# Delta chunk order, value projections and scaled residual moved in a four-layer kernel

## The chip, the cores and the metric

The kernel runs on one core of one Trainium2 chip. The metric is the device time of one execution in microseconds; the median of the runs counts.

## The reference, cut to what matters

The input is 8 sequences of 512 tokens with 512 channels, in float32. Four layers follow each other, each as `x = x + layernorm(layer(layernorm(x)))`: a gated delta-rule attention (6 heads of 64), a ternary feed-forward layer, a rotary softmax attention (16 heads of 32, causal, with its own RMS norm and residual), and a feed-forward layer with 4-bit weights. The change touches the first and the third:

```python
def step(S, inputs):                       # delta attention, per token
    q_t, k_t, v_t, g_t, b_t = inputs
    S = S * jnp.exp(g_t)[..., None, None]
    u = b_t[..., None] * (v_t - jnp.einsum('bhk,bhkv->bhv', k_t, S))
    S = S + jnp.einsum('bhk,bhv->bhkv', k_t, u)
    return (S, jnp.einsum('bhk,bhkv->bhv', q_t * scale, S))
...
scores = jnp.einsum('bshd,bthd->bhst', q, k) / jnp.sqrt(32.)   # rotary attention
probs = jax.nn.softmax(jnp.where(causal, scores, -jnp.inf), axis=-1)
out = jnp.einsum('bhst,bthd->bshd', probs, v).reshape(B, S, KEY_DIM)
return out @ wo + bo + residual
```

## The kernel before, in words

The four layers run as four stages one after the other. Within a stage, each engine (TensorE, VectorE, ScalarE, GpSimd, SyncE) has its own list of instructions in an order written out by hand, and waits on semaphore counters of the others. A wait stops everything behind it on its engine. Each stage walks over the 8 sequences, one trip a sequence; a trip also prepares parts of the next sequence and finishes parts of the one before.

**Delta stage** (`delta_attention`). A sequence is 4 chunks of 128 tokens. First the triangular system of each chunk and head is inverted for all chunks together; then a loop goes over the chunks c, because the state S of a chunk is needed by the next. In that loop TensorE issues, in order: `state_products` (keys and queries times S), `first_products` (key-key and query-key products of the next sequence, head pairs 0 and 1), `turn_values` (values and keys of the next sequence transposed), `solve`, `last_products` (pair 2), `outputs` (first the new state's part, then the chunk's output) and `differences` (L623 and L624, the decay exponents of the next sequence's chunk c+1). `differences` writes the banks that the transposed values and keys stand in, so it waits for `vn_ready` and `kd_ready`, and for the decay rows `rg` from GpSimd. VectorE issues in that loop:

```python
right_side(i, c, par)          # L1291, L1295: what solve needs
decay_state(i, c, par)         # L1298
lower_blocks(nxt, c)           # L1224: 6 operations, pair 2 behind its own wait
new_state(i, c)                # L1303, waits for the first part of outputs
output(i, c)                   # L1307, waits for the second part
scaled_values(nxt, c)          # L1246 -> vn
scaled_keys(nxt, c)            # L1250 -> kd
attention_blocks(nxt, c)       # L1224, 6 operations
```

At c = 0 `key_decay` stands ahead of the scaled values and `post_add` (the sequence before, added to x) behind the attention blocks; at c = 1 `normalise` (the input of the sequence after the next) stands there. `square_sum` ends a chunk. TensorE's `state_products` of the next chunk wait for the new state and for the output.

**Rotary stage** (`rope_attention`). A trip projects the queries and two of four value tiles, transposes keys and queries, and then goes over 8 head pairs with 4 steps each. A step's scores (TensorE, L1960 and L1963) go to VectorE, which takes their maxima (L2220); after four steps `shifts` (L2224, L2226) writes the negated maxima into the query stacks, `turn_maxima` transposes them, and ScalarE copies them (`qm_ready`). The scores of the first two pairs run ahead, in the lead; two sets of banks take turns there, so the scores of a step wait for the maxima two steps before. The value tiles 2 and 3 are projected inside the lead behind the steps in `V_LEAD` (12 matmuls each, L1916 to L1918), and VectorE copies each out after the maxima of the next step (L2213). Then the loop over the pairs j issues, per step, the scores of pair j+2, `shifted` (the transposed scores with the maxima taken off, L1985 and L1988, to ScalarE's exponential), and after the pair `weigh` (L2003, L2006). VectorE takes in each of the 24 steps, behind the maxima, one item of a list: 8 items of the layer's closing norm of the sequence before, 4 `residual` items (L2283: x normalised, for this layer's own residual), 9 items of the next sequence's opening norm. GpSimd adds the output bias to each residual (L2153). After the loop VectorE cuts the low parts of the next sequence's transposed input (L231), takes the reciprocal of the denominators (L2297), and alternates between scaling this sequence's outputs (L2232) and the next one's keys (L2194 to L2209), for which GpSimd makes the even products (L2141) from the sequence's bias-added projection. TensorE projects next key tiles meanwhile and spreads the denominators (L2016), for which it waits for the reciprocal.

## Time and profile before

| | |
|---|---|
| median of 3 runs | 3655.13 us (3654.89 to 3669.61) |
| the profiled execution's own time | 3663.52 us |
| its span | 3661.5 us |
| mean granted clock of TensorE | 0.916 of full speed |
| busy: TensorE, VectorE, ScalarE, GpSimd | 86%, 58%, 31%, 25% of the span |
| delta stage, about | 96 to 1300 us |
| rotary stage, about | 1950 to 2900 us |

Times in the rows are microseconds from the start of the span, unless marked ns. "[1.67 <-DVE da_kd L1250]" behind an instruction says that its engine sat idle for 1.67 us before it, and what it was released by. PE is TensorE, DVE VectorE, ACT ScalarE, POOL GpSimd. Consecutive equal instructions of an engine are merged in a timeline ("x6").

### The profile page before, as it was taken

The page shows a single profiled execution, that of the slowest core. Times are in us where ns is not written, and L with a number is a line of the kernel's source. Part 1 is how long each engine was busy: PE and PEld are TensorE (multiplying, and loading weights), DVE is VectorE, ACT ScalarE, POOL GpSimd, SP SyncE. Part 2 cuts the span into 40 slices and gives each one's busy share as a digit, 9 for nine tenths or more (in the row PEclk, how much of TensorE's full clock was granted, in tenths as well). Part 3 has the DMA queues.
Part 4 walks back from the last instruction along what each step waited for, and adds up shares of the span by engine and source line. Part 5 has one row for each costly group of instructions (what it writes and reads, how often), then busy time and mean ns, then how long its engine had stood idle before and what let it go on. Part 6 is the DMA issues. An engine that isn't in the chain of part 4 may idle for free. (4 is left out here: it accounts for less than half of the span.)

```text
span 3661.5 us, 70723 instructions
## 1 busy us (share of the span) xinstructions
PE 3142.4 (86%) x28567; PEld 1791.7 (49%) x28608; DVE 2140.9 (58%) x4148; ACT 1131.5 (31%) x2102; POOL 924.7 (25%) x716
## 2 busy tenths in 40 slices
PE   4799999899998726999996888888888689999998
PEld 2567767677676602444443434444444234444443
DVE  4555645656545268888887666766677563233322
ACT  3134232332331133333332344333433232122221
POOL 0111211312112014677772111111111051111111
PEclk9899889999898557999998999999999799999999
DMA  2000110101000033000000000000000140000000
GB/s 86 13 13 2 36 36 3 36 2 36 24 2 25 24 126 115 1 0 0 0 1 21 1 2 1 1 1 1 1 1 1 31 113 12 11 11 11 11 12 23
DMA packets 40853, 78.02 MB, mean 21 GB/s; under 512 B 4104, under 2 KB 8968, under 8 KB 40584
## 3 DMA queue, kind: packets, MB, share of 16 engines
q1 hardware_dynamic: 40584, 74.06, 6.3%
q8 instruction: 215, 3.52, 0.4%
q14 instruction: 54, 0.44, 0.0%
HBM read 57.27 MB, written 16.78 MB: 20 GB/s over the span
## 5 line engine op out<-in xcount | busy, mean ns | idle before, releaser
L2608 DVE SCALAR_TENSOR_TENSOR fp_h<-fp_up,fp_silu 128x512 f32<-128x512 f32 x88 | 60.8, 691 | 397.0 <-PE fp_up L2491 201.4
L2109 ACT ACTIVATE ra_prob<-ra_t 128x512 f32<-128x512 f32 (+3 forms) x512 | 196.7, 438 | 163.4 <-PE ra_t L1988 159.5
L2220 DVE TENSOR_REDUCE ra_mx<-ra_s 128x1 f32<-128x128 f32 x448 | 194.2, 475 | 86.4 <-PE ra_s L1963 82.6
L2564 POOL TENSOR_TENSOR fp_h_lo<-fp_h,fp_h_hi 128x512 f16<-128x512 f32 x88 | 107.8, 1224 | 517.4 <-ACT fp_h_hi L2540 517.4
L1186 DVE SCALAR_TENSOR_TENSOR da_acc<-da_b,da_taps,da_acc 128x511 f32<-128x511 f32 (+2 forms) x216 | 160.3, 744 | 113.4 <-ACT da_acc L905 107.7
L1609 PE MATMUL tf_y<-tf_w,tf_h_lo 128*128 128x512 bf16 x512 | 194.6, 380 | 12.9 <-DVE tf_h_lo L1731 11.6
L1608 PE MATMUL tf_y<-tf_w,tf_h_hi 128*128 128x512 bf16 x472 | 179.8, 381 | 24.0 <-DVE tf_h_lo L1731 23.9
L1686 POOL TENSOR_TENSOR tf_sq<-tf_h 128x512 f32<-128x512 f32 x120 | 178.2, 1485 | 84.3 <-DVE tf_h L1726 83.1
L1629 PE MATMUL tf_z<-tf_xT_hi,tf_w 128*128 128x512 f16 x512 | 195.9, 383 | 1.4 <-DVE tf_xT_lo L231 1.4
L1630 PE MATMUL tf_z<-tf_xT_lo,tf_w 128*128 128x512 f16 x512 | 195.6, 382 | 0.0
L1691 POOL TENSOR_TENSOR tf_total<-tf_total,tf_sq 128x512 f32<-128x512 f32 x120 | 170.2, 1418 | 9.4
L1726 DVE TENSOR_TENSOR tf_h<-tf_relu 128x512 f32<-128x512 f32 x128 | 136.5, 1067 | 52.9 <-ACT tf_relu L1657 49.9
L1657 ACT ACTIVATE tf_relu<-tf_z 128x512 f32<-128x512 f32 x128 | 76.4, 597 | 292.2 <-PE tf_z L1630 278.2
L2003 PE MATMUL ra_at<-ra_prob,ra_val 128*32 128x512 f32 (+3 forms) x1024 | 165.1, 468 | 0.0
L2006 PE MATMUL ra_den<-ra_prob,ra_tally 128*32 128x512 f32 (+3 forms) x1024 | 165.1, 468 | 0.0
L1960 PE MATMUL ra_s<-ra_kT,ra_qT 64*128 64x128 f16 x448 | 76.3, 337 | 95.3 <-DVE ra_mx L2220 89.7
L2489 PE MATMUL fp_gate<-fp_xT_hi,fp_w_hi 128*128 128x512 f16 x352 | 136.6, 388 | 19.9 <-ACT fp_silu L2536 15.6
L700 PE MATMUL da_b<-da_X,da_PB 64*64 64x32 f32 x2304 | 149.5, 228 | 0.2
L702 PE MATMUL da_b<-da_PB,da_X 64*64 64x32 f32 x2304 | 149.0, 228 | 0.0
L1916 PE MATMUL ra_t<-rw_w_hi,ra_xT_hi 128*128 128x512 f16 x384 | 145.8, 380 | 1.5 <-DVE ra_xT_lo L231 1.4
L1917 PE MATMUL ra_t<-rw_w_lo,ra_xT_hi 128*128 128x512 f16 x384 | 145.5, 379 | 0.0
L1918 PE MATMUL ra_t<-rw_w_hi,ra_xT_lo 128*128 128x512 f16 x384 | 145.5, 379 | 0.0
(387 smaller groups left out, 8204.7 us busy)
## 6 DMA issues: line engine op xcount, KB each, us to landing
fp_words<-fp_words SPq DMA_DIRECT2D x33, 256.0 KB
da_x_in<-x SPq DMA_DIRECT2D x8, 1024.0 KB, 5.5
da_x_res<-x SPq DMA_DIRECT2D x8, 1024.0 KB, 5.5
mixed<-da_x_res SPq DMA_DIRECT2D x8, 1024.0 KB, 4.3
io_x<-mixed SPq DMA_DIRECT2D x8, 1024.0 KB, 13.5
out<-io_x SPq DMA_DIRECT2D x8, 1024.0 KB, 4.3
fp_scl<-fp_scales SPq DMA_DIRECT2D x33, 128.0 KB
tq_stage<-W_fc_T SPq DMA_DIRECT2D x16, 256.0 KB, 5.2
```

What stands on the lines that cost most here:

```text
L700: pe.matmul(bank[r, q * 32:(q + 1) * 32], PB[r, g, q, :], sides(X[:, m:m + 1, :], n, 1)[r, 0], start=True, stop=True)
L1186: dve.scalar_tensor_tensor(out=ac, in0=B[bank][:, 0:T - back], scalar=taps[:, n, TAPS - 1 - back:TAPS - back], in1=ac, op0=ALU.mult, op1=A ...
L1608: pe.matmul(y_ps[t][:, :], hh[:, n % 2, tok], w2[:, n, :], start=(n == 0), stop=False)
L1609: mm = pe.matmul(y_ps[t][:, :], hl[:, n % 2, tok], w2[:, n, :], start=False, stop=(n == HC0 - 1))
L1629: pe.matmul(z_ps[n % 2][:, :], w1[:, k, hid], ln.hi[:, k, :], start=(k == 0), stop=False)
L1630: mm = pe.matmul(z_ps[n % 2][:, :], w1[:, k, hid], ln.lo[:, k, :], start=False, stop=(k == KC - 1))
L1686: pool.tensor_tensor(total[:, :] if n == 0 else sq[:, :], h[:, n % 2, :], h[:, n % 2, :], ALU.mult).then_inc(ev["sq_ready"].sem, 1)
L1691: pool.tensor_tensor(total[:, :], total[:, :], sq[:, :], ALU.add).then_inc(ev["total_ready"].sem, 1)
L2003: pe.matmul(at_ps[a_ * HD:(a_ + 1) * HD, k * P:T], val[:, k, 2 * j + e, :], wedge(j, e, k), start=(k == 0), stop=(k == TT - 1))
L2006: mm = pe.matmul(den_ps[b * HD:(b + 1) * HD, k * P:T], tally[:, g, :], wedge(j, e, k), start=(g == 0 and k == 0), stop=(g == QUADS - 1 and ...
L2109: act.activation(wedge(j, e, k), t_ps[step(j, k, e) % RING][:, k * P:T], ACT.Exp, scale=SCORE_SCALE).then_inc(ev["exp_done"].sem, 1)
L2220: dve.reduce_max(mx[:, j % 2, t, e:e + 1], banks[e][:, 0:(t + 1) * P], AX).then_inc(ev["mx_ready"].sem, 1)
```

## The change

In the delta stage the scaled values move between the two parts of the lower blocks, and the scaled keys ahead of the output; `key_decay` goes with them. A wait for the right side's completion is added, because the scaled values overwrite the values that it has read. In the rotary stage the value projections in the lead move from behind steps 2 and 5 to behind steps 4 and 7, the first maxima are turned behind step 6 instead of behind the lead, and the four residuals move from the main loop's list to behind the low cuts. As the next sequence's norm has by then overwritten the means, they are copied at the start of the trip (`mean1`); GpSimd takes the next norm's root ahead of the bias adds.

```diff
-            def lower_blocks(i, c):
+            def lower_blocks(i, c, pairs):
                 wait(dve, ev["e_ready"], i, 2 * c + 2)
-                wait(dve, ev["kk_ready"], i, 2 * c + 1)
-                for u in range(NG):
-                    if u == NG - 1:
-                        wait(dve, ev["kk_ready"], i, 2 * c + 2)
+                wait(dve, ev["kk_ready"], i, 2 * c + (2 if NG - 1 in pairs else 1))
+                for u in pairs:
                     ins = scaled_pair(NL, ncj, c, u, 1)
-                ins.then_inc(ev["nl_ready"].sem, 1)
+                if NG - 1 in pairs:
+                    ins.then_inc(ev["nl_ready"].sem, 1)
...
-                        lower_blocks(nxt, c)
+                        lower_blocks(nxt, c, range(NG - 1))
+                        if c == 0:
+                            key_decay(nxt, chain)
+                        wait(dve, ev["rhs_ready"], i, c + 1)
+                        scaled_values(nxt, c)
+                        lower_blocks(nxt, c, (NG - 1,))
                     if c + 1 < TT:
                         new_state(i, c)
+                    if not last:
+                        scaled_keys(nxt, c)
                     output(i, c)
                     if not last:
-                        if c == 0:
-                            key_decay(nxt, chain)
-                        scaled_values(nxt, c)
-                        scaled_keys(nxt, c)
                         attention_blocks(nxt, c)
...
-V_FIRST, V_LEAD = 2, (1, 4)
+V_FIRST, V_LEAD = 2, (3, 6)
+TURN_FIRST = 5
...
-                turn_maxima(i, 0)
+                        if j * TT + t == TURN_FIRST:
+                            turn_maxima(i, 0)
                 wait(pe, ev["v_ready"], i)
...
                 pool.tensor_tensor(rs1[:, :], ve1[:, :], half[:, :], ALU.pow).then_inc(ev["rs1_ready"].sem, 1)
+                if not last:
+                    ln.rstd(pool, i + 1)
                 for t in range(TT):
                     wait(pool, ev["ln_out"], i, t + 1)
                     pool.tensor_tensor(res[:, t, :], res[:, t, :], bo[:, :], ALU.add).then_inc(ev["res_ready"].sem, 1)
                 if not last:
-                    ln.rstd(pool, i + 1)
                     wait(pool, ev["nm_turned"], i)
...
                 dve.tensor_scalar(ve1[:, :], ln.mv[:, :, 1], LN_EPS, None, ALU.add).then_inc(ev["root_ready"].sem, 1)
+                dve.tensor_copy(mean1[:, :], ln.mv[:, :, 0]).then_inc(ev["root_ready"].sem, 1)
...
-                wait(dve, ev["rs1_ready"], i)
-
                 def residual(t):
-                    dve.tensor_scalar(res[:, t, :], x_tile(x_sb, i, t), ln.mv[:, t, 0:1], rs1[:, t:t + 1],
+                    dve.tensor_scalar(res[:, t, :], x_tile(x_sb, i, t), mean1[:, t:t + 1], rs1[:, t:t + 1],
                                       ALU.subtract, ALU.mult).then_inc(ev["ln_out"].sem, 1)
-                between = behind[TT + 1:] + [lambda t=t: residual(t) for t in range(TT)] + ([] if last else ln.steps(dve, i + 1))
+                between = behind[TT + 1:] + ([] if last else ln.steps(dve, i + 1))
...
                 if not last:
                     ln.cut_lo(dve, i + 1)
+                wait(dve, ev["rs1_ready"], i)
+                for t in range(TT):
+                    residual(t)
                 wait(dve, ev["o_ready"], i)
                 dve.reciprocal(recip[:, :], den_ps[:, :]).then_inc(ev["recip_ready"].sem, 1)
```

## Rows read from the trace of the kernel before

**Rows 1.** Busy time by engine in one stretch; columns PE, PEld, DVE, ACT, POOL, clock, DMA
```profile
96.00:1300.00 1204.00, 1077.97 (x15168) 818.86 (x15169) 646.42 (x1511) 344.27 (x610) 224.45 (x149) 0.88 0.06 19
```
**Rows 2.** Source view of L623, releasers: idle us in total, times
```profile
DVE da_kd L1250: 46.0, 24
```
**Rows 3.** Timeline of TensorE, sequence 3: start, us, engine, line, operation
```profile
672.35 0.32 PE L623 MATMUL da_b<-da_future,const_ident 128*128 128x384 bf16 x1 [1.98 <-DVE da_kd L1250]
...
685.17 0.32 PE L623 MATMUL da_b<-da_future,const_ident 128*128 128x384 bf16 x1 [1.67 <-DVE da_kd L1250]
```
**Rows 4.** Timeline of VectorE, sequence 3, chunk 1 and what follows
```profile
681.55 0.60 DVE L1224 SCALAR_TENSOR_TENSOR da_NL<-da_E,da_ncj,da_b 128x128 f32<-128x128 f32 x2 [1.35 <-PE da_b L631]
...
683.54 0.56 DVE L1307 TENSOR_TENSOR da_o<-da_decayed,da_qs 128x384 f32<-128x384 f32 x1 [1.11 <-PE da_qs L757]
684.01 0.55 DVE L1246 TENSOR_TENSOR da_vn<-da_b,da_nk 128x384 f32<-128x384 f32 x1
...
684.94 1.63 DVE L1224 SCALAR_TENSOR_TENSOR da_AT<-da_E,da_cj,da_b 128x128 f32<-128x128 f32 x6
...
689.94 0.54 DVE L1291 TENSOR_TENSOR da_decayed<-da_recur,da_eg 128x384 f32<-128x384 f32 x1
```
**Rows 5.** Timeline of VectorE, first operations of right sides in other chunks
```profile
247.45 0.56 DVE L1291 TENSOR_TENSOR da_decayed<-da_recur,da_eg 128x384 f32<-128x384 f32 x1 [0.51 <-PE da_qs L731]
...
377.78 0.56 DVE L1291 TENSOR_TENSOR da_decayed<-da_recur,da_eg 128x384 f32<-128x384 f32 x1 [0.53 <-PE da_qs L731]
...
401.80 0.56 DVE L1291 TENSOR_TENSOR da_decayed<-da_recur,da_eg 128x384 f32<-128x384 f32 x1 [1.44 <-PE da_qs L731]
...
1129.05 0.56 DVE L1291 TENSOR_TENSOR da_decayed<-da_recur,da_eg 128x384 f32<-128x384 f32 x1 [1.44 <-PE da_qs L731]
```
**Rows 6.** Timeline of TensorE, transposes that open the trip behind sequence 3
```profile
711.88 0.33 PE L219 MATMUL da_b<-const_ident,da_ln_x 128*128 128x128 f32 x1 [0.67 <-DVE da_vn L1246]
...
713.89 0.66 PE L219 MATMUL da_b<-const_ident,da_ln_x 128*128 128x128 f32 x4 [0.89 <-DVE da_AT L1224]
```
**Rows 7.** Timeline of TensorE, rotary stage, lead of sequence 2 and first loop scores
```profile
2218.79 0.23 PE L1960 MATMUL ra_s<-ra_kT,ra_qT 64*128 64x128 f16 x2 [0.79 <-DVE ra_mx L2220]
...
2219.06 0.39 PE L1916 MATMUL ra_t<-rw_w_hi,ra_xT_hi 128*128 128x512 f16 x1
...
2225.72 0.23 PE L1960 MATMUL ra_s<-ra_kT,ra_qT 64*128 64x128 f16 x2 [1.89 <-DVE ra_mx L2220]
```
**Rows 8.** Tile view of the maxima: ns of one, min/median/max, first and last start
```profile
L2220 DVE TENSOR_REDUCE ra_mx<-ra_s x448: 272/483/693, 1975.6 to 2855.8; 128x1 f32<-128x128 f32 x43, 128x1 f32<-128x384 f32 x43, 128x1 f32<-128x512 f32 x32, 128x1 f32<-128x256 f32 x32
```
**Rows 9.** Tile view of the residual
```profile
L2283 DVE TENSOR_SCALAR ra_res<-io_x,ra_ln_mv,ra_rs x32: 529/539/933, 1987.9 to 2836.3; 128x512 f32 x24, 128x512 f32<-128x512 f32 x8
L2153 POOL TENSOR_TENSOR ra_res<-ra_res,ra_bo x32: 1262/1267/1285, 1988.5 to 2836.9; 128x512 f32<-128x512 f32 x32
```
**Rows 10.** Tile view of the maxima, second operation of the shifts
```profile
L2226 DVE SCALAR_TENSOR_TENSOR ra_q_st<-ra_mx,ra_q_st x64: 195/196/1273, 1982.0 to 2856.7; 128x8 f16<-128x8 f32 x64
```
**Rows 11.** Timelines of VectorE and, last row, GpSimd behind the loop of sequence 2
```profile
2283.15 0.68 DVE L231 TENSOR_TENSOR ra_xT_lo<-ra_s,ra_xT_hi 128x512 f16<-128x512 f32 x1
2284.67 3.36 DVE L2297 RECIPROCAL ra_recip<-ra_den 128x512 f32<-128x512 f32 x1 [0.84 <-PE ra_den L2006]
...
2290.86 0.69 DVE L2232 TENSOR_TENSOR ra_k_st<-ra_k_st,ra_s 128x512 f32<-128x512 f32 x1 [1.82 <-PE ra_s L2016]
...
2292.32 0.42 DVE L2205 TENSOR_TENSOR ra_rot<-ra_prob 128x256 f32<-128x256 f32 x1
...
2288.65 0.96 POOL L2141 TENSOR_TENSOR ra_prob<-ra_prob,ra_table 128x256 f32<-128x256 f32 x1 [17.69 <-DVE ra_prob L2194]
```
**Rows 12.** Windows over two of the seven chunk loops; clock behind the POOL column
```profile
362.00:411.00 49.00, 40.18 (x381) 30.54 (x382) 35.37 (x96) 9.60 (x16) 9.17 (x8) 0.93 0.19 66
...
511.00:567.00 56.00, 47.95 (x376) 36.48 (x377) 35.43 (x96) 8.38 (x14) 9.62 (x8) 0.76 0.17 58
```
**Rows 13.** Timeline of GpSimd, decay rows in chunk 1 of sequence 3
```profile
675.20 2.29 POOL L1063 TENSOR_TENSOR da_rg<-da_mats,da_g 128x768 f32<-128x768 f32 x1 [3.33 <-PE da_b L624]
```

More of the change, by code:

```diff
@@ L1325, in begin @@
                 for c in range(TT):
-                    lower_blocks(0, c)
+                    lower_blocks(0, c, range(NG))
                     attention_blocks(0, c)
@@ L1848, in rope_attention @@
         res = s.sb("res", [P, TT, D], F32)
-        ve1, rs1 = s.sb("ve1", [P, TT], F32), s.sb("rs1", [P, TT], F32)
+        ve1, rs1, mean1 = s.sb("ve1", [P, TT], F32), s.sb("rs1", [P, TT], F32), s.sb("mean1", [P, TT], F32)
         t_ps = [s.ps(f"t{k}") for k in range(RING)]
@@ L1861, in rope_attention @@
                         proj_done=NKQ, qb_ready=NKQ, a_ready=NKQ, b_ready=NKQ, rot_ready=NKQ, hi_ready=NKQ, lo_ready=NKQ,
[L1862 removed]
+                        v_done=TT, v_ready=TT, root_ready=2, rs1_ready=1, ln_out=TT, res_ready=TT, slots_set=2,
                         stack_turned=2 * SC, kT_ready=SC, qT_ready=SC, score_ready=STEPS, mx_ready=STEPS, nm_hi=PAIRS, nm_ready=PAIRS,
```

1 line of the change is left out of this document (removed).

## The prediction

> **What bounds the kernel now.** I first read the busy times of the delta stage, 96 to 1300 us: TensorE 1078 of 1204 us, VectorE 646 [rows 1]. So time is to be had only from waits of TensorE, or from VectorE work that such waits hang on. Next I read who waits at the lines that the diff moves work around. The first matmul of the decay differences (L623) has lost 46.0 us in 24 waits, all to the scaled keys (L1250) [rows 2]. Of these, 21 belong to the seven trips that prepare a next sequence: seven first gaps (chunk 0 to 1) at 1.89 to 1.98 us, and fourteen at 1.67 [rows 3]. The three others are in the prologue, which keeps its order.
>
> The timeline of one gap (sequence 3, chunk 1) shows why. VectorE waits 1.35 us for the third pair of key products, makes the new state, waits 1.11 us for the outputs, adds them at 683.54, and only then does scaled values (684.01) and scaled keys, while TensorE has nothing left before the differences at 685.17. Behind them stand the six attention blocks (684.94), the next input's normalisation and the next right side (689.94) [rows 4].
>
> **The delta chunks.** Nothing is added but the order: values go into the 1.35 us wait, keys into the 1.11 us wait. They take 0.93 us together (684.01 to 684.94 [rows 4]), under half a microsecond each, so both waits cover them. The added wait for the right side's end is for an instruction of VectorE's own that ends some 2 us earlier, and the second part of the lower blocks waits for the same products as now. Queued behind both on VectorE is the new state, and behind that TensorE's next state products; if the values' cover were gone, the cost is at most 0.47 us per chunk.
>
> What TensorE gains is its wait at L623, as its queue holds nothing else for VectorE there. What VectorE gains is those 0.93 us less between output and next right side (in the first gap the key decay goes too, a small operation that I leave out). The next right side moves by the smaller of TensorE's gain and VectorE's gain plus the idle time that VectorE has in front of it.
> - First gaps: TensorE 1.89 to 1.98, VectorE 0.93 and at least 0.53 idle (377.8 us [rows 5]): 1.46 to 1.89 each, 11.9 in seven.
> - Second gaps: two have no idle, as at 689.94 [rows 4], and get 0.93; five have some, 0.51 in the first and 1.44 in the last [rows 5], and get 1.45 to 1.67: 10.0.
> - Third gaps: VectorE waits 1.44 us at least (401.8 us [rows 5]), so TensorE's full 1.67: 11.7.
> - Last chunk: the next trip's transposes wait 0.67 us for the values and 0.89 for the attention blocks [rows 6]. The attention blocks come 0.93 earlier, and the row expansion, the last cut and the output scales hang on them: 0.93 times seven, 6.5.
> Sum 40.1 us. What is late next: VectorE in the second gap, TensorE's own differences and state products elsewhere. Bounds: 26 us if VectorE sets all 28 gaps (0.93 each), 48 if all of TensorE's waits go (37 at L623, 1.56 times seven behind the loops), without the clock.
>
> **The rope lead.** Now the first value projection stands behind the second score step. VectorE has its maxima of steps 1 and 2 done and waits, until the projection's twelve matmuls let the third step through; TensorE then waits 0.79 us at step 5. The second projection takes from 2219.06 to about 2221.8, and the first scores of the main loop wait 1.89 us for the last maximum, until 2225.72 [rows 7]. I lay the new order out with the same durations (the two maxima of a step between 0.40 and 1.28 us, one taking 272 to 693 ns and the second overlapping the first [rows 8]; a value copy 0.6, estimated from the widest maximum; a projection 2.75; by estimate 0.14 from maximum to score and 0.4 back). Steps 1 to 4 run without idle, to 2217.8; VectorE then waits for the first projection (2215.9 to 2218.7) until 2219.0; step 6 and the transposed maxima follow at once; step 7 waits for maximum 5 until 2219.6; the second projection holds step 8 until 2222.5. Its maxima end at 2224.2, the value copy that TensorE awaits ends at 2224.8, and the main loop starts at 2224.9: 0.8 us earlier. Times eight: 6.4. Turning the first maxima earlier costs nothing, since their shifts are ready at 2218.1, before TensorE gets there, and gains nothing by itself, as in the old order they are turned ahead of that last wait too. Bounds: 0 (what the lead gains is waited for in the loop) and 1.9, the whole wait.
>
> **The residual.** Of its four steps per sequence in the main loop, some are stretched: 539 ns in the middle, 933 at most, and GpSimd adds the bias in 1267 ns each beside them [rows 9]. One maximum shift per sequence takes 1273 ns instead of 196 [rows 10], as it starts with the fourth bias add. Most of it hides in the time that a score needs to come back and behind the weighing at the end of a head pair; I put the gain at 0.3 us, near the low end, and eight times that at 2.4. Bounds 0 and 1.6 per sequence (1.08 for the shift, 0.39 for the longest residual, less for one more).
>
> Behind the loop the four residuals stand between the last low cut and the reciprocal. That reciprocal now waits 0.84 us for the last denominators [rows 11]. Four residuals at about 0.5 us make it about 1.1 us late if nothing disturbs them. What covers it: TensorE projects two key tiles in the meantime, and VectorE waits 1.82 us for the first spread denominators [rows 11], so up to some 1.7 us is free. The bias adds go with it: four of 1.27 us and the slot fill now stand on GpSimd ahead of the next sequence's first even products, which today start at 2288.65. By my layout these end near 2292, where the first rotation needs them (2292.32) [rows 11]. The cost is between nothing and 2.8 us a sequence, if residuals and bias adds take strict turns: the first residual takes 0.54, each of the three others would wait out a bias add of 1.27 and need some 0.35 of its own (my estimate), 5.4 us from 2283.8; the reciprocal would start near 2289.2, 4.5 late, less 1.7 covered. I take 0.5, near the low end, since four residuals queued without a gap may go through ahead of GpSimd. Times seven (the last sequence has a long idle there): 3.5 us lost. The copied means are one small operation per sequence in idle time: nothing.
>
> The rows show stretched residuals beside bias adds [rows 9]. The Trainium skill, "SBUF — State Buffer", section "Who interferes with whom", says that a tensor-scalar operation in a two-port mode and a GpSimd instruction hold a shared port pair for their whole length, and the other one blocks fully. By that rule the turns above could be strict, a result of its own, weighed below as the third rival; the trace agrees in so far as 0.93 us is far more than 0.54.
>
> **Sum.** 40.1 + 6.4 + 2.4 - 3.5 = 45.4 us. The profiled execution took 3663.52 us (span 3661.5 and 2.0 around it), so 3618.1; it lies 8.4 above the median of 3655.13, from which the same gain gives 3609.7. I say 3610.
>
> **The rivals.** About 0.5%, 18 us, is what a measurement of this kernel can tell from no change.
> 1. *The clock goes along.* The chunk loops show the granted clock between its two levels of 1.2 and 2.4 GHz: 0.93 in the loop that took 49 us, 0.76 in the one that took 56 [rows 12]; that is 41 us per unit of clock and loop. If shorter waits hold all seven near 0.93 instead of about 0.85, the middle of the two, seven loops (287 us per unit) give 23 us more: 3587. For it: fewer idle spots; against: the same order of work gave both of today's clocks.
> 2. *VectorE becomes the bound* in all gaps: delta 26 instead of 40.1, so 3624. For it: the second gap has it already; against: the idle time in the third gaps.
> 3. *Strict turns in the tail*: 2.8 times seven, 19.6 instead of 3.5, so 3626. For it: the stretched residuals; against: the middle of 539 ns, so at least half of them are hardly stretched.
> 4. *Slower: the clock falls in the chunk loops.* The wait removed ahead of the differences partly comes back ahead of the solve, in one piece (in the second gaps without idle VectorE moves by 0.93 and TensorE by 1.67, so 0.7 us of it). If that puts the loops at the low level, at 41 us per unit and loop the gain is gone once the seven loops' mean falls from 0.85 to 0.69; at 0.65 the time is 3655 - 45.4 + 57, 3667. For it: 0.76 in one loop today; against: TensorE's total idle time falls.
> 5. *The change moves the wait only*: the differences start early, and what follows waits for something else, such as GpSimd's decay rows, which start only when the differences before them are done. Only the rope's 5 us stay: 3650. Against: the rows made from 675.20 on end at 677.5 [rows 13], 6 us before the differences that need them can start.
>
> **How the numbers follow.** Forecast 0.52; rivals 0.12, 0.10, 0.07, 0.09, 0.10. Faster by over 0.5% are the forecast and rivals 1 to 3: 0.81. Within 0.5%: 0.10. Slower: 0.09. The range leaves out rivals 4 and 5 and the far half of the first: 3578 to 3640. The likeliest case by itself spans 3598 to 3624 (delta 31 to 48, rope 0 to 9).
>
> **What would show it.** Right: L623 no longer waits for L1250 in the trips (46.0 falls to the prologue's 9); the idle time ahead of the outputs (L1307) falls from 1.11 to some 0.6; the second gaps have no idle ahead of the right side; the chunk loops are 5 to 6 us shorter each. In the rope stage the wait of 1.89 us falls below 1.2, no shift takes 1.27 us, and the reciprocal starts 1 to 2 us behind the low cut without a TensorE wait at the spread. Wrong: L623 waits for another releaser, the loops' granted clock falls, or TensorE waits at the spread for the reciprocal by more than 1 us.

## The result, and where the time went

The changed kernel takes 3656.0 us (median of 20 runs, 3638.4 to 3666.6) against 3668.7 us for the kernel before in the same session (20 runs, 3654.9 to 3690.1). The ratio is 0.9958, with a 95% interval of 0.9943 to 0.9973, which is 10 to 21 us faster. The forecast was 45 us of gain and 3610 us, with a range that ended at 3640: the sign came out, the size did not. (The forecast started from a median of three runs; from this one the same gain leads to 3623 us, still 33 below what was measured.) The profiled execution of the changed kernel took 3645.8 us, 17.7 less than the one that the forecast was made from; it lies 10 us below the median of its kernel, that one 5. All sums below are between these two executions.

Whole-kernel rows of the page of the changed kernel (span, busy time of each engine, and the queue that loads instructions: packets, MB, share):

```profile
span 3643.8 us, 70818 instructions
PE 3140.2 (86%) x28608; PEld 1789.9 (49%) x28608; DVE 2150.4 (59%) x4156; ACT 1129.9 (31%) x2102; POOL 922.9 (25%) x716
...
q14 instruction: 81, 0.66, 0.1%
```

The delta stage over the same part of the program as [rows 1], now 23 us shorter (columns PE, PEld, DVE, ACT, POOL, clock, DMA), and the releaser at L623 that answers to [rows 2] (scaled keys: idle us, times):

```profile
96.00:1277.00 1181.00, 1070.84 (x15169) 820.98 (x15170) 653.43 (x1506) 342.79 (x610) 217.03 (x149) 0.88 0.06 20
...
  DVE da_kd L1249: 10.8, 3
```

36.7 us of waiting at L623 are gone, in all 21 places where they were expected to go. The three waits that stay are the prologue's, 10.8 us instead of 9.3: the lower blocks there wait for all three head pairs ahead of their first operation now. The granted clock of the stage is 0.88, as before. So the wait was removed, and yet not the time. Where it went is seen when the start of every right side (L1295 before, L1294 after) is read from VectorE's timeline and the distances are summed over the seven sequences that prepare a next one. This table is worked out from those starts, one execution each. The first block has the old delta order, the second the new one, the third the new one with work added or moved (see the experiments). A gap 0-1 is the time from chunk 0's right side to chunk 1's; the last column is from a sequence's last right side to the next sequence's first:

```
us, seven sequences     gap 0-1  gap 1-2  gap 2-3   three gaps   behind them
before                    93.5     93.7     93.9       281.1        731.2
before_shift              96.2     88.8     89.9       274.9        731.5
rope_only                 92.3     88.3     90.8       271.4        737.8
lead_only                 95.7     90.0     97.4       283.1        743.0
before_fill               94.6     99.2     92.3       286.2        729.7

after                     82.6     97.4     82.9       262.8        721.2
delta_only                82.8     93.6     81.3       257.7        730.5
after_early               85.0     93.3     79.7       258.0        726.1

delta_fill                82.9     79.4     70.8       233.1        735.1
fill_pad                  87.4     81.3     76.1       244.8        733.5
after_fill                87.5     81.2     72.3       241.0        730.5
delta_spread              82.0     84.6     72.5       239.0        725.3
best_all                  90.0     82.2     77.6       249.8        731.4
best_all_spread           83.1     77.7     70.0       230.8        726.7
```

First and third gaps gained 10.9 and 11.0 us, as forecast (11.9 and 11.7). The second gaps lost 3.7 where 10.0 of gain were forecast. Two executions of one delta order can lie 5 to 8 us apart in a column, but the second gaps of the new order are above 93 in all three executions, and those of the old one (without added work) between 88.3 and 93.7. The reader sees why in one of them, sequence 3 (counted from 0), chunk 1. Timeline of TensorE and VectorE of the changed kernel (start, us, engine, line, operation, idle time before and its releaser):

```profile
674.70 1.51 PE L742 MATMUL da_recur<-da_rhs,da_X 64*64 64x64 f32 x12 [2.44 <-DVE da_rhs L1294]
...
669.00 3.46 DVE L281 TENSOR_TENSOR da_x_res<-da_x_res,da_ln_x 128x512 f32<-128x512 f32 x4
...
673.88 0.56 DVE L1294 TENSOR_TENSOR da_rhs<-da_vn,da_decayed 128x384 f32<-128x384 f32 x1
...
682.46 0.55 DVE L1306 TENSOR_TENSOR da_o<-da_decayed,da_qs 128x384 f32<-128x384 f32 x1 [1.92 <-PE da_qs L757]
682.93 1.63 DVE L1224 SCALAR_TENSOR_TENSOR da_AT<-da_E,da_cj,da_b 128x128 f32<-128x128 f32 x6
684.49 3.06 DVE L196 TENSOR_SCALAR da_ln_x<-da_x_in,da_ln_mv,da_ln_rs 128x512 f32<-128x512 f32 x4
...
688.97 0.56 DVE L1294 TENSOR_TENSOR da_rhs<-da_vn,da_decayed 128x384 f32<-128x384 f32 x1
```

TensorE comes early to the solve of chunk 1 (L742) and waits 2.44 us in one piece for the right side, because VectorE has the four post adds (L281, 3.46 us) ahead of it. Then it solves at the low clock. The windows of these three chunks show it (clock behind the POOL column), first the kernel before, then the changed one:

```profile
665.00:678.00 13.00, 11.02 (x95) 8.13 (x93) 9.54 (x26) 2.65 (x4) 3.11 (x2) 0.82 0.08 28
678.00:691.00 13.00, 10.29 (x104) 7.83 (x102) 10.46 (x27) 1.43 (x3) 2.61 (x2) 1.00 0.43 140
691.00:706.00 15.00, 12.54 (x91) 9.24 (x92) 7.26 (x21) 1.47 (x3) 0.83 (x1) 0.66 0.20 68
...
662.00:674.00 12.00, 9.24 (x96) 7.14 (x96) 10.61 (x27) 2.64 (x4) 2.29 (x2) 1.00 0.06 22
674.00:689.00 15.00, 13.64 (x96) 10.68 (x96) 10.14 (x26) 1.47 (x3) 2.42 (x2) 0.66 0.41 129
689.00:701.00 12.00, 11.22 (x90) 8.80 (x90) 6.87 (x21) 1.37 (x3) 0.83 (x1) 0.72 0.24 84
```

The outputs start 8.58 us behind the right side (673.88 to 682.46), and VectorE follows from there without idle for 6.51 us to the next right side: a gap of 15.09, in which the outputs waited for TensorE at 1.2 GHz (the clock granted between 673.88 and 682.46 is 0.52).

One sequence could be an accident, so here is the time at the lower level over all seven. It is worked out from the granted clock of each gap (a gap's length, times the missing share of the clock, times 2, as the lower level is half); the last column is the part that lies between a right side and its outputs:

```
us at 1.2 GHz           gap 0-1  gap 1-2  gap 2-3   three gaps   up to the outputs
before                    33.8     28.1     37.2        99.1         27.3
before_shift              39.0     14.9     29.4        83.2         25.6
rope_only                 25.8     19.0     29.8        74.6         13.5
lead_only                 37.3     17.8     45.8       100.8         31.1
before_fill               36.6     26.0     26.8        89.5         13.6

after                      3.2     51.2     37.5        92.0         69.7
delta_only                 4.5     41.0     34.1        79.6         60.8
after_early               14.7     38.6     30.7        84.0         60.5

delta_fill                 4.3      0.0     10.2        14.6         12.2
fill_pad                  26.7      0.0     22.8        49.5         31.5
after_fill                26.4      0.0     13.7        40.1         29.4
delta_spread              14.5     34.1      6.8        55.4         39.9
best_all                  38.2      0.0     26.4        64.5         43.5
best_all_spread           21.1      0.0      0.0        21.1         16.2
```

The new order has about as much time at the lower level as the old one, but in other places: it left the first gaps and came into the second ones, and it lies where the outputs wait for TensorE.

The rotary stage I cut in the same way, from the starts of the lead, of the main loop's first and last shifted scores, of the reciprocal, of the spread denominators and of the output projection, each summed over the eight trips (the last column, to the next trip's lead, over seven):

```
us, eight trips   lead   main loop   to recip.  to spread  to output  to next lead
before            95.5     432.5       47.0       38.8       96.4       198.8
after             91.3     426.0       68.3       27.2       97.5       203.4
lead_only         91.4     422.1       48.6       38.8       96.8       198.7
rope_only         91.3     423.6       68.2       27.2       97.8       199.0
delta_only        95.9     433.9       47.0       38.8       95.4       203.3
fill_pad          95.6     435.5       47.1       38.6       96.5       198.8
after_early       91.3     413.4       48.7       38.8       96.8       203.7
best_all          91.4     417.9       48.8       38.6       96.8       199.0
best_all_spread   91.3     421.4       48.8       38.7       96.8       198.8
```

Forecast was a gain of 5.3 us here; it is a loss of 4.6. The lead gave 4.3, the loop 6.6, the way from the last shifted scores to the output projection cost 10.8, and 4.6 went where the forecast looked at nothing: from a trip's end to the next lead.

The tail of one trip, VectorE, GpSimd and TensorE of the changed kernel, to be set beside [rows 11]:

```profile
2259.88 0.68 DVE L231 TENSOR_TENSOR ra_xT_lo<-ra_s,ra_xT_hi 128x512 f16<-128x512 f32 x1
2260.48 3.81 DVE L2287 TENSOR_SCALAR ra_res<-io_x,ra_mean,ra_rs 128x512 f32 x4
2264.21 3.35 DVE L2304 RECIPROCAL ra_recip<-ra_den 128x512 f32<-128x512 f32 x1
...
2261.10 5.54 POOL L2159 TENSOR_TENSOR ra_res<-ra_res,ra_bo 128x512 f32<-128x512 f32 x4 [33.65 <-DVE ra_res L2287]
...
2267.61 1.13 PE L2019 MATMUL ra_s<-ra_recip,ra_spread_den 128*128 128x512 f32 x2 [0.99 <-DVE ra_recip L2304]
```

The four residuals take 3.81 us beside the bias adds, the reciprocal starts 2.8 us later behind the low cut than it did, and TensorE waits 0.99 for it. The tile view says the same of all 32: the residual's middle is 1012 ns where [rows 9] had 539.

```profile
L2287 DVE TENSOR_SCALAR ra_res<-io_x,ra_mean,ra_rs x32: 536/1012/1495, 2022.5 to 2840.3; 128x512 f32 x24, 128x512 f32<-128x512 f32 x8
```

And at the start of a trip VectorE stands still for some 3 us, and no engine releases it. Two of the five places, on VectorE's timeline of the changed kernel:

```profile
2294.61 0.17 DVE L2271 TENSOR_SCALAR ra_ve<-ra_ln_mv 128x4 f32<-128x4 f32 x1 [2.95 <-issue]
...
2415.02 0.17 DVE L2271 TENSOR_SCALAR ra_ve<-ra_ln_mv 128x4 f32<-128x4 f32 x1 [3.06 <-issue]
```

### The profile page after: what moved, and what is told of

The parts are those of the page before. It is cut to its first block and busy times, and to the rows that moved or that the text cites. A ratio compares the mean times of both kernels' runs of the same rounds, so it can differ in the third digit from the quotient of the medians.

```text
span 3643.8 us, 70818 instructions
## 1 busy us (share of the span) xinstructions
PE 3140.2 (86%) x28608; PEld 1789.9 (49%) x28608; DVE 2150.4 (59%) x4156; ACT 1129.9 (31%) x2102; POOL 922.9 (25%) x716
## 5 line engine op out<-in xcount | busy, mean ns | idle before, releaser
L1610 PE MATMUL tf_y<-tf_w,tf_h_hi 128*128 128x512 bf16 x512 | 194.8, 380 | 33.3 <-DVE tf_h_lo L1733 33.2
```

What stands on the lines that cost most here:

```text
L1610: pe.matmul(y_ps[t][:, :], hh[:, n % 2, tok], w2[:, n, :], start=(n == 0), stop=False)
```

## The experiments

**The two halves.** Theory: the delta order alone gains what the whole change gains, and the rope part alone loses a little.

delta_only is the changed kernel with the rotary stage of before; rope_only the other way round.

> The new order of VectorE's chunk work alone; the rope stage as in the kernel before. The changed kernel's trace has the right sides of the last delta sequence 23.2 us earlier than before and its rope stage 4.6 us worse. If the two parts add up (theory), this kernel ends about 23 us below before and some 5 us below the changed one, and its rope trips have the lengths of the kernel before (lead to main 11.9, shifted to reciprocal 6.0 us). The clock of TensorE falls in the solve of chunk 1 as in the changed kernel (period of chunk 1 about 15 us, 12.6 before). Rival: the gain of the delta stage was luck of the clock in one execution; then it is anywhere from 0 to 40 us, and the period of chunk 1 is not near 15 in most sequences.

Measured: 3647.1 us, ratio 0.9949 [0.9923, 0.9974], 24 us below before in the same session. The delta stage gained 25.4 us to the last right side. What I had not expected: it carries the 3 us waits at the trip starts (81 packets) although its rotary stage is that of before. The column to the next lead is 203.3.

> The rope part alone (value projections behind steps 3 and 6, first maxima turned behind step 5, scaled residual behind the main loop); the delta stage as before. Theory: 4 to 6 us slower than before: lead 0.5 us shorter in each of eight trips, shifted to reciprocal 1.1 longer in seven, and about 1.0 longer from a trip's end to the next trip's first scores at the five back edges of the loop over trips, where VectorE waits about 3 us with nothing that releases it. As forecast before the result: 0.8x8 + 0.3x8 - 0.5x7 = 5.3 us faster.

Measured: 3668.1 us, 1.0006 [0.9985, 1.0027]: no change that can be told (the 4 to 6 us expected lie inside the interval), with the costs of the tail in place (68.2 and 27.2), but no waits at the trip starts and 54 packets. So the trip starts' 4.6 us come with the delta order, not with anything in the trip.

**One instruction more ahead of the loop.** My first thought was that the added copy of the means had moved the loop.

```
+            dve.memset(shim[:, :], 0.0)
             tiles(0, 0, TT)
             evacuate(0, TT)
             each_trip(dve, trip, seqs)
```

> The kernel before with one VectorE memset of 128x1 ahead of the loop over rope trips; nothing else is changed, and the result does not use it. Theory (the loop's body lies one instruction further on and so crosses one more block of code, fetched again at each back edge): VectorE shows about 3 us of idle time with issue as its releaser at five trip starts, the instruction queue q14 has about 80 packets instead of 54, and each of five back edges costs about 1.0 us: 5 us slower. Rival (the wait comes from what the changed trip itself issues, its added copy and the later residuals): no such waits, 54 packets, no time.

Measured: 3667.5 us, 0.9992 [0.9977, 1.0007], 54 packets, no waits. The theory failed in this form. But counted in the program, VectorE has the same number of instructions ahead of that loop with and without the memset (a separate wait fell away), and again the same in rope_only. The new delta order has 39 more, nearly all of them waits. The place of the loop was still open.

**Where the loop lies.** delta_fill (next) with 61 one-column memsets in the first trip, in VectorE's wait ahead of the reciprocal, so that the loop lies 61 instructions further on, 100 further than in the kernel before:

```
+                if first:
+                    for k_ in range(61):
+                        dve.memset(shim[:, k_:k_ + 1], 0.0)
                 wait(dve, ev["o_ready"], i)
```

> delta_fill with 61 VectorE memsets of one column, each of its own, in the first rope trip just ahead of the reciprocal, where VectorE is idle for some 8 us. They do nothing but move the loop over trips 61 instructions on. The new delta order has 39 instructions more than the old one ahead of that loop (waits for the most part). Theory (where the loop lies decides: 39 further on its 318 instructions reach into one more block of code, which is fetched again at each back edge; 61 further it fits again): the five waits of about 3 us with issue as releaser at VectorE's trip starts go, the instruction queue falls from 81 packets to 54, a trip's end to the next first scores is 28.4 us instead of 29.3, and the whole is 5 us below delta_fill, up to 9 if the main loops that follow also regain the 52.7 us of before. Rival (the new delta order leaves something else behind, or the wait is the branch itself): waits and packets stay, and the time is that of delta_fill or 3 us more.

The same place on VectorE's timeline, two trips of this kernel, and its instruction queue:

```profile
2289.80 0.17 DVE L2274 TENSOR_SCALAR ra_ve<-ra_ln_mv 128x4 f32<-128x4 f32 x1 [0.48 <-DVE ra_res L2265]
...
2408.45 0.17 DVE L2274 TENSOR_SCALAR ra_ve<-ra_ln_mv 128x4 f32<-128x4 f32 x1 [0.48 <-DVE ra_res L2265]
...
q14 instruction: 56, 0.46, 0.0%
```

The wait is the 0.5 us of the kernel before, the packets are gone, and the column to the next lead is 198.8 again. Nothing but the place of the loop was changed, so the place is the cause. In the time it does not show: 3625.6 us, ratio 0.9895 [0.9861, 0.9928], against 3626.7 for delta_fill; the 4.5 us are in the rows only. The profiled execution of fill_pad was even 10 us longer than that of delta_fill, as the three gaps of its delta stage, the same program, took 244.8 us and not 233.1. The Trainium skill, "Runtime: NRT & Kernel Launch", section "Instruction fetch mechanics", says that most engines hold two blocks of 256 instructions, and that a taken branch to a target outside them waits for a fetch. By that rule a loop of 318 instructions is free where it lies in two blocks and is paid for at each back edge where it reaches into a third; the trace agrees in waits and packets, and no run here shows the size of a block or where one begins.

**The wait ahead of the solve filled with work.** The clock theory: it falls in the solve because TensorE stood idle ahead of it. TensorE repeats the eight transposes that come before the wait (same tiles, same values), twice at chunk 1 and once at chunk 2:

```
-            def turn_values(i, c, par):
+            def turn_values(i, c, par, extra=0):
                 wait(pe, ev["e_ready"], i, 2 * c + 2)
+                for _ in range(extra):
+                    for k in range(GC):
+                        pe.transpose(B[0][:, toks(k)], v[:, k, toks(c)], ident[:, :])
...
-                        turn_values(nxt, c, 1 - par)
+                        turn_values(nxt, c, 1 - par, (0, 2, 1, 0)[c])
```

> delta_only with TensorE made to repeat the eight transposes ahead of the solve, two extra times at chunk 1 and once at chunk 2, into the same tiles with the same values: work for the time in which it waits for the right side. Theory (the clock falls in the solve because TensorE stood idle for 2.4 us ahead of it): the granted clock of chunk 1's solve stays near 1, output to output falls from 8.5 to about 5.2 us, the period of chunk 1 from about 15 to about 12, and the whole is 15 to 20 us below delta_only. Rival (the clock falls for another reason, or the added transposes only put the right side off): the clock still falls, and the time is that of delta_only or up to 20 us more.

Measured: 3626.7 us, 0.9890 [0.9869, 0.9910], 20 us below delta_only. The windows of sequence 3, and the solve of chunk 1 on TensorE's timeline:

```profile
650.00:662.00 12.00, 11.54 (x113) 9.13 (x111) 10.39 (x27) 2.65 (x4) 2.30 (x2) 0.94 0.01 4
662.00:674.00 12.00, 9.93 (x103) 7.79 (x102) 10.40 (x27) 1.43 (x3) 2.30 (x2) 1.00 0.55 180
674.00:683.00 9.00, 8.36 (x91) 6.55 (x91) 6.92 (x21) 1.36 (x3) 0.83 (x1) 1.00 0.31 112
...
663.24 0.47 PE L747 MATMUL da_recur<-da_rhs,da_X 64*64 64x64 f32 x5 [1.13 <-DVE da_rhs L1299]
```

The clock stays at its upper level from the solve on, the second gap is 11.4 us instead of 12.9 (15.1 in the changed kernel), and the third 9.4. Work that nobody needs made the kernel 20 us faster: the second gaps' sum falls from 93.6 to 79.4, the third's from 81.3 to 70.8. From the first right side to the last the stage is 44 us shorter than before, where the forecast had 40.1; in the profiled executions of after_fill and fill_pad, which have the same delta stage, it is 41 and 34. A part of that is not the forecast's own gain: the third gaps lost 23 us where only 11.7 of waits were there, so falls that the kernel before had went too. The clock is what the added work changes: in the second gaps there is no time at the lower level in any of the five kernels that have it in the new order, against 38.6 to 51.2 us in the three executions without it.

**The same work in the kernel before.** Is it worth as much without the change?

> The kernel before with the same added transposes, nothing of the change. Theory A (the fall of the clock in chunk 1's solve came with the change, as the wait for VectorE was drawn together ahead of the solve): little gain, within 8 us of before, since the old order waits after the differences. Theory B (the clock falls ahead of the right side in either order and the added work is worth the same in both): about 20 us faster than before.

Measured: 3669.7 us, 1.0009 [0.9986, 1.0031]. Nothing: theory A. In the old order the wait ahead of chunk 1's solve is 0.20 us and the idle time lies ahead of the differences [rows 3], so the transposes only lengthen the chunk, and the clock goes on falling (89.5 us at the lower level in the three gaps, 99.1 without them):

```profile
662.00:675.00 13.00, 11.02 (x95) 8.10 (x93) 9.55 (x26) 2.65 (x4) 3.10 (x2) 0.83 0.08 28
675.00:689.00 14.00, 12.33 (x111) 9.28 (x109) 9.17 (x26) 1.47 (x3) 2.29 (x2) 0.88 0.42 150
```

**The same work in the changed kernel.**

> The whole change with the added transposes of delta_fill. If the clock in the solve is what the change lost in the delta stage, the delta stage is 38 us ahead of before here too, and the whole is about 20 us below the changed kernel and 35 below before (some 3635 us), near the lower part of what was forecast. If the gain of delta_fill hangs on its rope stage instead, there is less.

Measured: 3635.5 us, 0.9917 [0.9889, 0.9946], 20 us below the changed kernel, as expected. Its last delta right side is 33.9 us ahead of before, not 38; in two of its sequences the first gap took 14.5 us.

**A shorter wait instead of a filled one.** VectorE's post adds and normalises are spread over more chunks:

```
-                    if not first and c == 0:
-                        post_add(prv)
-                    if ahead and c == 1:
-                        normalise(at(i, 2))
+                    if not first and c < 2:
+                        post_add(prv, ((0, 1, 2), (3,))[c])
+                    if ahead and 1 <= c < 3:
+                        normalise(at(i, 2), ((0,), (1, 2, 3))[c - 1])
```

> delta_only with VectorE's other work spread over the chunks: of the four post adds that stand ahead of chunk 1's right side, one goes to chunk 1; of the four normalises that stand ahead of chunk 2's, three go to chunk 2. It shortens TensorE's wait ahead of chunk 1's solve from 2.4 us to about 1.6 and adds nothing for TensorE to do. Theory (length of the wait drives the fall of the clock): fewer and shorter falls in the chunk loop, chunk 0 to 1 falls from 12.1 to about 11.3 us, and the whole is 5 to 15 us below delta_only. Rival (TensorE's share of work, not this one wait): the falls stay where they are, chunk 2's solve gets a wait of its own, and the time is that of delta_only within 5 us.

Measured: 3624.8 us, 0.9876 [0.9849, 0.9902], 22 us below delta_only, more than expected. But the reason is only half right. Windows of sequence 3, and its two solves:

```profile
645.00:656.00 11.00, 9.25 (x96) 7.14 (x96) 9.65 (x25) 2.65 (x4) 2.29 (x2) 1.00 0.01 2
656.00:670.00 14.00, 12.78 (x90) 9.90 (x90) 8.34 (x24) 1.47 (x3) 2.29 (x2) 0.63 0.12 43
670.00:680.00 10.00, 9.81 (x104) 7.56 (x101) 8.43 (x25) 1.36 (x3) 0.82 (x1) 1.00 0.40 153
...
657.22 1.05 PE L742 MATMUL da_recur<-da_rhs,da_X 64*64 64x64 f32 x9 [1.84 <-DVE da_rhs L1295]
...
671.28 0.41 PE L742 MATMUL da_recur<-da_rhs,da_X 64*64 64x64 f32 x4 [0.19 <-DVE da_rhs L1295]
```

At chunk 1 the wait is still 1.84 us and the clock falls in the solve as before (0.63). At chunk 2 the wait is down to 0.19 us and the clock stays up. The gain is half that (third gaps 81.3 to 72.5) and half the second gaps (93.6 to 84.6), where three normalises fewer stand between VectorE's outputs and the next right side.

**The lead alone.** Only the three places in the lead, in the kernel before:

```
-V_FIRST, V_LEAD = 2, (1, 4)
+V_FIRST, V_LEAD = 2, (3, 6)
+TURN_FIRST = 5
```

> The kernel before with the two value projections behind steps 3 and 6 and the first maxima turned behind step 5, residuals and delta order as before. Theory from the traces: lead to main loop 11.4 us instead of 11.9 in each of eight trips, all other segments of a trip as before apart from the main loop, whose length follows the clock: 4 us faster, between 0 and 12 with the main loop. As forecast before the result it was 0.8x8 = 6.4.

Measured: 3658.4 us, 0.9963 [0.9942, 0.9983], 11 us faster than before. The lead itself gives 4.1 us, as in the changed kernel. The rest is in the main loop, 10.4 us shorter over eight trips, and its delta stage, which is that of before, was 12.4 us longer in the profiled execution. So the lead is the better half of the rope part: rope_only, which has it too, is no faster than before, and its rows have the late reciprocal's cost on top.

**The residuals ahead of the low cuts.** They stay out of the main loop but lie in VectorE's wait for the attention outputs:

```
                 assert not between
-                if not last:
-                    ln.cut_lo(dve, i + 1)
                 wait(dve, ev["rs1_ready"], i)
                 for t in range(TT):
                     residual(t)
+                if not last:
+                    ln.cut_lo(dve, i + 1)
                 wait(dve, ev["o_ready"], i)
```

> The changed kernel with the four scaled residuals ahead of the next sequence's low cuts rather than behind them, so that they lie in VectorE's wait for the attention outputs. Theory (the tail of the trip is longer because the residuals put the reciprocal off, and the bias adds behind them keep GpSimd and the shared port busy): last shifted to reciprocal falls from 8.8 towards 6.0 us and the trip by 1.15, in seven trips 8 us below the changed kernel. Rival (the tail is bound by the wait for the attention outputs and the residuals only collide elsewhere): the low cuts come later by 3.8 us instead and the next projections with them; no gain or some 3 us a trip slower.

Measured: 3632.1 us, 0.9922 [0.9890, 0.9954], 24 us below the changed kernel, three times what I expected. The reciprocal is again where [rows 11] had it, with the same 0.84 us of wait:

```profile
2251.18 0.69 DVE L231 TENSOR_TENSOR ra_xT_lo<-ra_tp,ra_xT_hi 128x512 f16<-128x512 f32 x1 [5.49 <-ACT ra_xT_hi L226]
...
2253.30 3.36 DVE L2304 RECIPROCAL ra_recip<-ra_den 128x512 f32<-128x512 f32 x1 [0.84 <-PE ra_den L2009]
```

That is the 8.8 us in seven trips that the theory priced. The other 12.5 are main loops of 51.2 to 52.5 us where the changed kernel had 52.7 and 54.6 by turns in the middle six trips. Windows from 2 to 3 us ahead of the main loop of trip 3, first the changed kernel, then this one:

```profile
2318.00:2334.00 16.00, 11.15 (x120) 5.60 (x122) 13.01 (x31) 7.10 (x18) 0.00 (x0) 0.65 0.01 1
2334.00:2374.00 40.00, 32.18 (x446) 15.47 (x440) 22.41 (x60) 20.75 (x52) 1.01 (x1) 0.93 0.01 1
```

```profile
2310.00:2326.00 16.00, 10.76 (x136) 5.53 (x136) 13.60 (x33) 7.00 (x18) 0.00 (x0) 0.79 0.01 2
2326.00:2366.00 40.00, 31.13 (x474) 15.80 (x463) 25.28 (x60) 22.97 (x58) 6.92 (x6) 1.00 0.01 2
```

The difference is the clock in the first 16 us (0.65 against 0.79) and again in the 40 us behind (0.93 against 1.00). Why the loop starts at a better clock when the tail of the trip before has no wait at the spread, I only infer from all seven trips going the same way; in rope_only, with the late residuals, four trips had loops of some 51.5 us too, and best_all and best_all_spread, with the early ones, have loops of 417.9 and 421.4 in the sum, not 413.4. So a part of the 12.5 is this one execution's.

**All cures together**, without and with the spread order:

> The whole change with three cures: the added transposes (delta_fill), the residuals ahead of the low cuts (after_early) and the 61 memsets that move the loop (fill_pad). If the three are independent: about 20 + 12 + 4 us below the changed kernel, the main loops near 51.4 us, last shifted to reciprocal 6.0, back edge 28.4: some 3610 to 3620 us. If they share the same gain (the clock falls elsewhere instead), it stays at the 3625 to 3635 of the single cures.

> best_all with the post adds and normalises spread as in delta_spread. With TensorE kept at work in the wait, the wait itself is what is left: chunk 0 to 1 falls from 12.3 to about 11.5 us and chunk 1 to 2 from 11.4 to about 9.4, while chunk 2 to 3 rises from 9.4 to about 11.5; 0 to 6 us below best_all. Rival: chunk 2 has no added transposes to spare for its longer wait, and the clock falls there: 5 us above best_all or more.

Measured: best_all 3607.9 us, 0.9824 [0.9795, 0.9854]; best_all_spread 3596.2 us, 0.9794 [0.9767, 0.9820]. The gains add up (20 us of after_fill and 24 of after_early against the changed kernel, 48 together), and the spread order, which I gave 0 to 6 us, is worth 12 on top. In the two profiled executions all three gaps are shorter with it, the third too (77.6 to 70.0), so the rival's fall at chunk 2 did not come about; how much of the first gap's 6.9 us is the order and how much falls of the clock in one execution, these runs don't separate. The last one is 60 us below the changed kernel and 73 below before. Its windows of sequence 3:

```profile
644.00:656.00 12.00, 11.45 (x111) 9.18 (x110) 10.35 (x26) 2.65 (x4) 2.29 (x2) 0.92 0.01 2
656.00:667.00 11.00, 10.34 (x107) 8.06 (x105) 9.39 (x25) 1.43 (x3) 2.30 (x2) 1.00 0.10 36
667.00:677.00 10.00, 9.17 (x96) 7.14 (x96) 8.46 (x24) 1.36 (x3) 0.82 (x1) 1.00 0.49 177
```

## Why the prediction was wrong

The forecast of 45.4 us against 17.7 leaves 27.7 to explain. By its own terms:

- **Second gaps**, 10.0 forecast, 3.7 lost: 13.7 of the 27.7. This is the step that failed. The prediction let each right side come earlier "by the smaller of TensorE's gain and VectorE's gain" at an unchanged clock, and priced the wait that comes back ahead of the solve at 0.7 us under the fourth rival. It came back as 2.44 us at chunk 1 and some 1.45 at chunk 2, since TensorE saves in every place and VectorE's post adds do not move. Chunk 1's solve and outputs then ran at 1.2 GHz, in whole or in part, in six of the seven sequences, and the time at the lower level in the second gaps rose from 28.1 to 51.2 us. At an unchanged clock the step was near: a second gap with no time at the lower level takes 12.64 us in the kernel before (sequences 3 and 4) and 11.41 in delta_fill, 1.2 less. The fifth rival did not come about, as L623 waits for nothing in place of the keys. The fourth had place and mechanism right, but it was given 0.09 and a price by the mean clock of the loop (0.65 to 0.85). The mean did not fall (0.88 over the stage in both kernels); the place of the fall moved to where the outputs hang on it. delta_fill shows it by taking the fall out of the second gaps, and before_fill by gaining nothing in the old order, where the fall lay elsewhere.
- **First and third gaps**, 23.6 forecast, 21.9 measured. The size came out, for the first gaps by luck. Third gaps with no time at the lower level take 11.20 us before and 9.37 in the changed kernel, 1.83 less where 1.67 were forecast, and the time at the lower level is alike (37.2 and 37.5): right in mechanism. First gaps with none take some 12.3 us in the old order (rope_only, sequences 1 and 4) and 12.1 in the changed kernel, and VectorE comes to the next right side without idle in both, so the order itself gave little there. The six sequences with post adds gained 7.2 us while their time at the lower level fell from 30.4 to 3.2 us, and sequence 0, which has no post adds, gained 3.7 alone.
- **Behind the chunks**, 6.5 forecast, 10.0 measured; that column lies between 721 and 743 us over all these executions, so the term can't be told from the scatter.
- **The start**, nothing forecast: the first right side came 5.0 us later in the profiled execution. It lay between 220.8 and 229.5 us in all kernels, with the old delta order too (228.4 in before_shift), so most of it is this execution's luck; up to 1.5 can be the longer waits in the prologue.
- **The tail of the rope trip**, 3.5 forecast, 10.8 measured: 7.3 more. The mechanism was right, the size was not: I took four residuals at about 0.5 us "since four residuals queued without a gap may go through ahead of GpSimd". They took 0.95 each, and the reciprocal came 2.8 us later, less 1.65 of cover. That is 1.15 us a trip plus 0.1, seven times; the other 2.0 are in the last trip, and lead_only has them too, so they belong to that trip's earlier loop end and not to the residuals. The third rival, strict turns, had 5.4 us for the four; measured are 3.81 on VectorE and 5.54 on GpSimd, where four undisturbed bias adds take 5.07 [rows 9]. By the rule of the Trainium skill, "SBUF — State Buffer", section "Who interferes with whom", a VectorE operation in a two-port mode and a GpSimd instruction share a port pair, and one blocks for the other's whole length; the trace agrees that both are stretched, but the sum lies between strict turns and none, and no run here shows the port.
- **The back edges**, not forecast: 4.6. The prediction said of the delta order "Nothing is added but the order". A wait can be an instruction of its own, and 39 instructions more moved another stage's loop.
- **The lead**, 6.4 forecast, 4.3 measured: 0.53 us a trip instead of 0.8. The layout was right in what ends last: it is the second value copy, and the wait there is not below 1.2 us as the prediction's mark has it, but 2.05 (the row below answers to the last of [rows 7]). The projection starts earlier, and its copy queues behind the maxima.

```profile
2202.55 0.23 PE L1963 MATMUL ra_s<-ra_kT,ra_qT 64*128 64x128 f16 x2 [2.05 <-DVE ra_val L2218]
```

- **The main loop**, 2.4 forecast, 6.6 measured: 4.2 more. The stretched shift is gone as expected (200 ns at most, 1273 in [rows 10]). But lead_only, whose residuals stay in the loop, has loops that are 10.4 us shorter, so the gain isn't shown to come from the residuals. A loop's length goes with the clock granted in it, which the prediction did not price: in the changed kernel's middle six trips 52.7 us at 0.87 and 54.6 at 0.84, by turns.

Together: 13.7 + 1.7 - 3.5 + 5.0 + 7.3 + 4.6 + 2.1 - 4.2, and 1.0 in the two other stages, make the 27.7. Further marks missed: the chunk loops are 2.6 us shorter each, not 5 to 6; in sequence 3, chunk 1, the idle time ahead of the outputs is 1.92 us where the forecast had 0.6; the reciprocal starts 3.65 us behind the low cut, not 1 to 2, and TensorE waits 0.99 us at the spread.

What stays open: what lets the clock fall in one sequence and not in the next. The wait alone does not decide. Behind 2.44 us ahead of chunk 1's solve it fell in six sequences of the changed kernel, and behind 1.41 us ahead of chunk 2's in sequence 1. But 2.24 us ahead of chunk 2's solve left it up in sequence 0 of delta_only, and 1.58 in four sequences of delta_fill, where a fifth, with the same wait, fell. The 1.13 us that stay behind the added work at chunk 1 let it fall in no sequence. In after_fill two first gaps take 14.5 us: there the clock is at its lower level from the first right side on, a place that gets no added work, and why it falls in some sequences and not in others isn't settled.

## What to carry to other kernels

When a wait of TensorE is removed, ask where TensorE will stand next, for how long in one piece, and what it does right behind: a scattered wait that becomes one wait ahead of a chain of small dependent matmuls can cost more at the low clock than it gave, as in the second gaps here. Then shorten that wait from the side that sets it, or fill it with matmuls that change nothing, and read the clock of each stretch, not the stage's mean. When an edit adds waits or splits a step, look at the first instruction of every later loop for an idle time with no releaser, and at the packets of the instruction queue.

## What the runs showed of the hardware

- Matmuls that nobody needs, put into a wait of TensorE, made the kernel 20 us faster (3647.1 to 3626.7) and took the time at the lower clock in the second gaps from 41.0 us to none; the same matmuls in the old order gave nothing (1.0009 [0.9986, 1.0031]).
- A loop of 318 VectorE instructions cost about 3 us of VectorE's time and 0.9 us of the trip at each of five back edges when it lay 39 instructions further on, and none of that when it lay 100 further on (81 packets of the instruction queue against 54 and 56).
- A residual on VectorE takes 539 ns in the middle where the four are spread over the main loop, and 1012 where they stand together beside GpSimd's bias adds, which themselves go from 1267 to 1446 ns.
